# A decoder's selective scan: seven of 32 state products move from VectorE to GpSimd, in a new order of side work

## What was changed

In the slots 1, 5, 9, 13, 17, 21 and 25 of a step the scan writes its states over u in SBUF, and GpSimd, two slots later, multiplies them by C in place; its products have a semaphore of their own. VectorE's side work now runs between a slot's scan and its product, in smaller pieces (`conv`, `best_expert`, `slots_of` and others yield between their instructions). All tables have new values, the two draining steps have tables of their own and spread their PSUM jobs over four banks, and the scaling of `w_xa` moves from step -1 to step 0.

```diff
-        POOL_AT = {"delta1": 6, "delta2": 10, "delta3": 13, "ctx": 15, "scatter": 21, "delta0": 30, "xn": 32}
+        POOL_AT = {"delta1": 4, "delta2": 4.01, "delta3": 11, "scatter": 19, "ctx": 20, "delta0": 31, "xn": 32}
...
+        for s in (NB, NB + 1):
+            last_jobs = sorted(sum(jobs_of[s], []), key=lambda j: FIRST_PART(PE_DRAIN, j))
+            jobs_of[s] = [last_jobs[k::4] for k in range(4)]
...
+        POOLED = tuple(range(1, SLOTS - Q, 4))
+        MADE = SLOTS - len(POOLED)
+        made = lambda s: s + 1 - sum(p <= s for p in POOLED)
+        pooled = lambda s: sum(p <= s for p in POOLED)
+
+        def product_made(eng, b, s):
+
+            if s in POOLED:
+                eng.wait_ge(pooled_ready, b * len(POOLED) + pooled(s))
+            else:
+                need(eng, p_ready, b * MADE + made(s))
...
-        def woven(side, main, scan):
+        def woven(side, main, scan, after=None):
...
                 while due < s + 1:
                     due = next(side, NEVER)
+                if scan and after:
+                    after(s)
...
# ScalarE, main(s)
-                    need(act, p_ready, b * SLOTS + (s + 1 - 2))
+                    if s - 2 in POOLED:
+                        act.wait_ge(scan_done, b * SLOTS + (s - 1))
+                    else:
+                        product_made(act, b, s - 2)
...
# GpSimd, main(s), behind the product for u
+                    if s - 2 in POOLED:
+                        q = (s - 2) % Q
+                        pool.wait_ge(scan_done, b * SLOTS + (s - 1))
+                        nc.gpsimd.tensor_tensor(u[:, (s - 2) % 4], u[:, (s - 2) % 4], bc[:, 1, q * QN:(q + 1) * QN, :], ALU.mult
+                                                ).then_inc(pooled_ready, 1)
...
# VectorE
-                    nc.vector.tensor_tensor_scan(h, h, u_flat[:, s % 4, :], 0.0, ALU.mult, ALU.add).then_inc(scan_done, 1)
+                    states = u_flat[:, s % 4, :] if s in POOLED else h
+                    nc.vector.tensor_tensor_scan(states, h, u_flat[:, s % 4, :], 0.0, ALU.mult, ALU.add).then_inc(scan_done, 1)
+
+                def product(s):
+                    if s in POOLED:
+                        return
+                    q = s % Q
+                    g = b * SLOTS + (s + 1)
+                    h = decays[s % 2]
                     dve.wait_ge(scan_done, g)
                     nc.vector.tensor_tensor(u[:, s % 4], h.rearrange("p (n l) -> p n l", n=QN), bc[:, 1, q * QN:(q + 1) * QN, :],
                                             ALU.mult).then_inc(p_ready, 1)
 
-                woven(side(b, par), main, stages(b)[2])
+                woven(side(b, par), main, stages(b)[2], product)
...
# TensorE, main(s)
-                    pe.wait_ge(p_ready, b * SLOTS + (s + 1))
+                    product_made(pe, b, s)
```

More of the change, by code:

```diff
@@ L225, in build_decoder @@
             "softplus_step", "softplus_ready", "delta_step", "delta_done"))
-        decay_ready, u_ready, scan_done, p_ready, sum_done, y_done = map(sem, (
-            "decay_ready", "u_ready", "scan_done", "p_ready", "sum_done", "y_done"))
+        decay_ready, u_ready, scan_done, p_ready, pooled_ready, sum_done, y_done = map(sem, (
+            "decay_ready", "u_ready", "scan_done", "p_ready", "pooled_ready", "sum_done", "y_done"))
         x_res_loaded, ctx_loaded, ctx_step, ctx_ready = map(sem, ("x_res_loaded", "ctx_loaded", "ctx_step", "ctx_ready"))
@@ L251, in apart @@
             eng.sem_inc(wait_kept, 1)
[L254 to L257, removed]
[5 rows of a table removed]
-        ACT_AT = {"norm2.0": 0, "drop0": 2, "tap0": 2.01, "norm2.1": 3, "tap1": 4, "tap2": 4.01, "tx0": 5, "tx1": 5.01,
[3 rows of a table removed]
-        DVE_AT = {"norm2.1": 1, "conv0": 2, "conv1": 3, "conv2": 3.01, "gate3": 3.02, "best": 6, "mask": 6.01, "conv3": 10,
-                  "res0": 12, "res1": 12.01, "gate0": 14, "corr0": 15, "chance": 16, "slots": 16.01, "corr1": 18,
-                  "patches": 21, "gate1": 24, "corr2": 26, "corr3": 26.01, "gate2": 26.02, "norm2.0": 30}
-        POOL_AT = {"delta1": 6, "delta2": 10, "delta3": 13, "ctx": 15, "scatter": 21, "delta0": 30, "xn": 32}
+        JOB_BANK = {"xi0": 0, "xi1": 1, "xi2": 0, "xi3": 1, "tx0": 1, "tx1": 1, "rt": 0, "rank": 1, "xp": 0, "out0": 0,
+                    "out1": 1, "dt0": 0, "dt1": 0, "dt2": 1, "dt3": 1, "z0": 1, "z1": 0, "z2": 1, "z3": 0, "t0": 1, "t1": 0,
+                    "plug": 1, "ssq": 0, "xatt0": 1, "xatt1": 1}
+        PE_AT = {"xi0.0": 0, "xi0.1": 0.01, "xi1.0": 0.02, "xi1.1": 0.03, "xi2.0": 2, "xi2.1": 2.01, "tx0": 3, "tx1": 3.01,
[5 rows of a table added]
+        ACT_AT = {"norm2.0": 0, "tap0": 3, "tap1": 3.01, "norm2.1": 4, "tap2": 4.01, "tx0": 5, "tx1": 5.01, "tap3": 8,
[3 rows of a table added]
+        DVE_AT = {"norm21.0": 1, "norm21.1": 2, "norm21.2": 3, "conv0.1": 3.01, "conv0.2": 3.02, "conv0.3": 3.03,
[7 rows of a table added]
+        POOL_AT = {"delta1": 4, "delta2": 4.01, "delta3": 11, "scatter": 19, "ctx": 20, "delta0": 31, "xn": 32}
         in_order = lambda names: {name: k for k, name in enumerate(names.split())}
@@ L273, in build_decoder @@
                                dt2 dt3 ssq""")
-        ACT_FIRST = in_order("""w_z tap0 tap1 tap2 tap3 square silu z0 z1 z2 z3 xp sp0 sp1 sp2 sp3 logs skip""")
-        DVE_FIRST = in_order("""conv0 w_xa conv1 conv2 conv3 masks0 masks1 masks2 masks3 masks4 masks5 masks6 masks7 corr0 corr1
-                                corr2 corr3""")
+        ACT_FIRST = in_order("""w_z skip tap0 tap1 tap2 tap3 z0 z1 z2 silu xp square z3 sp0 sp1 sp2 sp3 logs""")
+        DVE_FIRST = in_order("""conv0.1 conv0.2 conv0.3 conv1.1 conv1.2 conv1.3 conv2.1 conv2.2 conv2.3 conv3.1 conv3.2 conv3.3
+                                masks0 masks1 masks2 masks3 masks4 masks5 masks6 masks7 corr0 corr1 corr2 corr3""")
+        PE_DRAIN = in_order("""out0.0 out0.1 tx0 plug out0.2 out0.3 out1.0 out1.1 out1.2 out1.3 tx1 rt t0 rank t1 xatt0.0 xatt0.1
+                               xatt0.2 xatt1.0 xatt1.1 xatt1.2""")
+        ACT_DRAIN = in_order("""norm2.0 drop0 tx0 norm2.1 drop1 sq0 sq1 depool tx1 hx0 t0 hx1 t1 exp""")
+        DVE_DRAIN = in_order("""norm21.0 mask gate3 norm21.1 norm21.2 res0.0 patches res0.1 res0.2 res1.0 res1.1 res1.2 best.0
+                                best.1 best.2 best.3 best.4 chance.0 chance.1 slots.0 slots.1 slots.2 slots.3 norm20.0 norm20.1
+                                norm20.2""")
+        POOL_DRAIN = in_order("""ctx scatter""")
         FIRST_PART = lambda at, job: at[job if job in at else job + ".0"]
@@ L415, in body @@
                             sp.wait_ge(u_ready, b * SLOTS + (SLOTS - Q + q + 1))
-                            sp.wait_ge(p_ready, b * SLOTS + (SLOTS - Q + q + 1))
+                            apart(sp)
+                            product_made(sp, b, SLOTS - Q + q)
                         for w in range(2):
@@ L732, in logarithms @@
                     logs(b)
-                return together(ACT_AT if not first else ACT_FIRST, *(part() for part, there in (
+                return together(ACT_FIRST if first else ACT_DRAIN if not scan and not pre else ACT_AT, *(part() for part, there in (
                     (rows, tail), (routing, tail), (dropped, tail), (taps, pro), (silus, pro or scan), (channels, pro), (steps, pro),
@@ L870, in next_rows @@
                     nc.gpsimd.tensor_tensor(xn, xT, rinv[:, 1:2, :].to_broadcast([P, DC, L]), ALU.mult).then_inc(xn_ready, 1)
-                return together(POOL_AT, *(part() for part, there in (
+                return together(POOL_DRAIN if not scan and not pre else POOL_AT, *(part() for part, there in (
                     (late_steps, scan), (first_steps, pro), (scatter, tail), (context, epi), (next_rows, pre)) if there))
@@ L945, in patch_masks, with moments @@
                                                 ALU.is_equal, ALU.max, accum_out=mask[:, c, b:b + 1]).then_inc(s_mask, 1)
-            def moments(e, k, h, step_of, name):
+            def moments(e, k, h, step_of, name, piece):
+                n = e * 8 + 2 * k
+                yield f"{piece}.1"
                 job_copied(dve, step_of, name)
-                n = e * 8 + 2 * k
                 nc.vector.bn_stats(st[:], r[0:H, h]).then_inc(mv_step, 1)
+                yield f"{piece}.2"
                 dve.wait_ge(mv_step, n + 1)
@@ L956, in layer_norm2 @@
             def layer_norm2(step_of, e, h):
+                yield f"norm2{h}.0"
                 bank, free = job_full(dve, step_of, f"xatt{h}")
@@ L961, in layer_norm2 @@
                 nc.vector.scalar_tensor_tensor(r[0:H, h], r[0:H, h], ln[:, h, 7:8], bank[0:H, 0:D], ALU.mult, ALU.add).then_inc(free, 1)
-                moments(e, 2 + h, h, step_of, f"xatt{h}")
+                yield from moments(e, 2 + h, h, step_of, f"xatt{h}", f"norm2{h}")
             def gated(b, par, j):
@@ L974, in conv @@
                 nxt = b + 1
-                dve.wait_ge(tap_ready, nxt * 4 + (j + 1))
```

(38 more changed lines are left out.)

## What the kernel has to compute

```python
delta = softplus(einsum('blr,dr->bld', dt, dt_proj_w) + dt_proj_b)
deltaA = exp(delta[..., None] * A)                          # decay
deltaBu = delta[..., None] * Bm[:, :, None, :] * xc[..., None]   # u
def step(h, inp):
    dA, dBu, c = inp
    h = dA * h + dBu
    y = einsum('bdn,bn->bd', h, c)                          # product with C, summed over states
    return (h, y)
y = (scan of step over l) + xc * Dp
out = einsum('bld,ed->ble', y * silu(z), out_proj_w)
```

## Baseline

| what | value |
|---|---|
| time, median of 3 runs | 2866.54 us (2864.99 to 2867.36) |
| profiled execution: time, span | 2864.87 us, 2863.1 us |
| TensorE matmul busy in the span | 2575.8 us (90%) |
| VectorE busy | 2266.5 us (79%) |
| ScalarE busy | 1704.4 us (60%) |
| GpSimd busy | 1426.4 us (50%) |

### Its profile

The page is one execution under the profiler, slowest core; times in us unless marked ns, Lnnn a source line. Parts: engine busy times, 40 slices in busy tenths (PEclk is TensorE's granted clock), DMA queues, the critical chain, the costliest instruction groups (busy, mean ns, idle before and its releaser), DMA issues.

```text
span 2863.1 us, 36967 instructions
## 1 busy us (share of the span) xinstructions
PE 2575.8 (90%) x11808; PEld 2143.3 (75%) x11808; DVE 2266.5 (79%) x2456; ACT 1704.4 (60%) x3875; POOL 1426.4 (50%) x868
## 2 busy tenths in 40 slices
PE   4689998989899898989989899998769999999997
PEld 4577877778787776878778787877537888888886
DVE  4899999999999999999999999999933444434442
ACT  2576776867777786767678776767643333233331
POOL 0577667667667766766776766677710100000110
PEclk8799999999999999999999999999978999999999
DMA  7114202022020202212020211202033333343320
GB/s 211 58 39 150 75 17 75 22 74 72 26 82 18 75 17 79 61 38 82 18 74 18 78 52 46 75 17 68 16 124 114 114 117 121 108 139 115 114 101 13
DMA packets 90903, 208.35 MB, mean 73 GB/s; under 512 B 7742, under 2 KB 16574, under 8 KB 90498
## 3 DMA queue, kind: packets, MB, share of 16 engines
q1 hardware_dynamic: 81506, 184.61, 20.7%
q0 software_dynamic: 5120, 14.21, 1.6%
q10 hardware_dynamic: 4096, 7.34, 0.8%
HBM read 176.69 MB, written 29.98 MB: 72 GB/s over the span
## 4 chain that ended last, share of the span: by engine, by line
PE 46%; DVE 25%; issue 15%; POOL 7%; ACT 5%; DMA 1%; SPq 1%; DVEq 0%; POOLq 0%; ACTq 0%
DVE ring L1143 15%; PE ring L1444 12%; PE work L1444 11%; PE work L1277 8%; PE y L1430 7%; POOL arena L884 6%; DVE arena L984 2%; PE work L1256 2%; PE work L1293 2%; DVE arena L1145 2%; ACT ring L748 2%; PE work L1340 1%; DVE arena L944 1%; ACT arena L561 1%; DVE arena L992 1%
## 5 line engine op out<-in xcount | busy, mean ns | idle before, releaser
L884 POOL TENSOR_TENSOR arena<-arena 128x896 f32<-128x896 f32 x512 | 1058.9, 2088 | 581.9 <-PE y L1430 532.3
L1143 DVE TENSOR_TENSOR_SCAN ring<-ring,arena 128x896 f32<-128x896 f32 x512 | 1036.2, 2024 | 27.3 <-ACT ring L748 16.5
L748 ACT ACTIVATE ring<-arena,small 128x224 f32<-128x224 f32 x2048 | 794.5, 436 | 298.1 <-DVE arena L1145 297.6
L1430 PE MATMUL y<-arena,cst_sb 128*128 128x224 f32 x4096 | 868.9, 362 | 105.7 <-DVE arena L1145 105.7
L1430 PEld LDWEIGHTS y<-arena,cst_sb 128*128 128x128 f32 x4096 | 780.1, 194 | 166.2 <-DVE arena L1145 128.7
L1145 DVE TENSOR_TENSOR arena<-ring,arena 128x896 f32<-128x896 f32 x512 | 558.8, 1091 | 17.6
L1256 PE MATMUL work<-arena 128*128 128x224 f32 x1984 | 400.3, 358 | 52.9 <-DVE arena L984 47.1
L1256 PEld LDWEIGHTS work<-arena 128*128 128x128 f32 x1984 | 380.6, 193 | 61.0 <-DVE arena L984 52.6
L1200 DVE SCALAR_TENSOR_TENSOR hidden_lo<-work,hidden_hi 128x448 fp32r<-128x448 f32 x128 | 80.0, 625 | 387.9 <-ACT hidden_hi L788 387.9
L897 POOL DMA_INDIRECT out<-res,ids x32 | 42.7, 1333 | 670.1 <-DVE mst L1185 645.2
L788 ACT ACTIVATE hidden_hi<-work 128x448 fp32r<-128x448 f32 x128 | 69.7, 544 | 422.0 <-PE work L1444 422.0
(11 more groups left out here) (151 smaller groups left out, 2936.3 us busy)
## 6 DMA issues: line engine op xcount, KB each, us to landing
weights<-in_w SPq DMA_DIRECT2D x64, 1024.0 KB, 7.1
arena<-bc_rows SPq DMA_DIRECT2D x128, 448.0 KB, 4.5
arena<-in_ctx SPq DMA_DIRECT2D x16, 896.0 KB, 9.2
expert_rows<-x2e SPq DMA_DIRECT2D x1, 7224.0 KB, 31.9
xrow<-expert_rows SPq DMA_DIRECT2D x8, 903.0 KB, 11.1
arena<-in_xT SPq DMA_DIRECT2D x16, 448.0 KB, 9.5
arena<-in_x SPq DMA_DIRECT2D x16, 448.0 KB, 3.6
out<-arena ACTq DMA_DIRECT2D x32, 224.0 KB, 2.4
```

What stands on the lines that cost most here:

```text
L748: last = nc.scalar.activation(decays[s % 2][:, i * L:(i + 1) * L], delta[:, k, :], ACT.Exp, scale=a_neg[:, n:n + 1])
L884: nc.gpsimd.tensor_tensor(u[:, s % 4], dx[:, k:k + 1, :].to_broadcast([P, QN, L]), bc[:, 0, q * QN:(q + 1) * QN, :], ALU.mult).then_inc(u_ ...
L1143: nc.vector.tensor_tensor_scan(h, h, u_flat[:, s % 4, :], 0.0, ALU.mult, ALU.add).then_inc(scan_done, 1)
L1430: last = nc.tensor.matmul(o, ident, u[:, s % 4, i, :], start=False, stop=(q == Q - 1 and i == QN - 1))
```

## Measured

Run time went down by 4.3%.

The changed kernel takes 2742.40 us (median of 4 runs, 2735.68 to 2746.64) beside 2866.51 us, a ratio of 0.9565 (95% interval 0.9546 to 0.9585): 124 us faster. The forecast was 2788 us between 2755 and 2832 us: the direction was right, the gain was more than half as large again as forecast, and the time lies outside the range. The profiled execution took 2746.64 us, the longest of the four, so the spans differ by 118.3 us only.

The account below looks back on a forecast made before the run. The prediction took VectorE to bound the scan stage, with the limit passing to TensorE. It summed 74 us from 16 scan steps and 5 us from the drain to 2788 us, between 2755 and 2832.

Parts of the forecast that it names:

- the one that put the new order at 5 us: Side work and drain: VectorE's new orders mostly move work; the drain before the experts may give a few us, taken as 5.
- the term for the products: Scan stage: seven products per step leave VectorE, 60% of 7.6 us counted as real, 74 us over 16 steps.
- VectorE sets the pace, TensorE stands close behind and takes over the limit: Scan stage: VectorE 117.7 us per step, TensorE 113.4; after the change VectorE about 110.1, TensorE unchanged and limiting.
- The scan keeps its time, a product on GpSimd costs 2.088 us, and the two engines do not slow each other: Scan stage: scan stays 2.02 us; seven GpSimd products of 2.088 us add 14.6 us per step, without mutual slowing.
- 60% of the 7.6 us per step: Scan stage: the share of VectorE's saved product time counted as real, a step of 118.6 us, 74 us in 16 steps.
- a GpSimd product come 1.0 us later than VectorE's: Scan stage: TensorE waits in line for products, and one from GpSimd arrives 1.0 us later than VectorE's would.
- The forecast's strongest case for slower: Scan loop: every GpSimd product holds it up 2.088 us; a step gains 14.6, loses 7.6; about 2978 us; slower had chance 0.09.
- The new orders mostly move VectorE's other work: VectorE's side work: the new orders mostly move it.
- The drain: forecast 5 us: Drain before the experts, TensorE busy 49.2 of 80 us: own order and four banks give a few us, taken as 5.
- The base step of 123.2 us: Scan stage: the time between two passes of the chain at the same place, taken as the step of 32 slots.
- the gain of 4.6 us per step: Scan stage: the step falls to 118.6 us, 4.6 us less, from counting 60% of 7.6 us as real.

## Afterwards

### Why the prediction was wrong in size

The main cause of the 124 us is the new order of the engines' side work, start and drain included: without any product on GpSimd it took 2786.7 us, 81 us less than before. The seven products per step taken off VectorE gave the other 44 us, and only on the new one of the two orders: both together took 2742.4 us, while GpSimd's products in the old order took 2942.4 us, 75 us more than before. The step of the forecast that failed is the one that put the new order at 5 us, all of it in the drain; the term for the products was too large, which hid a part of the miss.

- **VectorE sets the pace, TensorE stands close behind and takes over the limit: right.** With both changes TensorE is busy 1644.66 of 1700 us in the scan stage, VectorE 1569.68, and TensorE's share of the chain rose from 46% to 65%.
- **The scan keeps its time, a product on GpSimd costs 2.088 us, and the two engines do not slow each other: right.** The scan took 2015 to 2023 ns and the product 2085 ns.
- **60% of the 7.6 us per step is real, 74 us in all: the term was too large, and it hid a condition.** On the new order the products gave 44 us, 36% of 16 times 7.6. VectorE did lose its time (117.2 us per step without pooling, 109.5 with it: busy share times mean step), but TensorE's 114.8 us lie under a step of 118.6 us. In the old order they gave a loss: the forecast let a GpSimd product come 1.0 us later than VectorE's, but GpSimd made delta ahead of a product whose scan was done, TensorE stood still up to 4.2 us for one, and such waits came to 111.7 us in the stretch from 200 to 1900 us. Moving only delta's three pieces brought that kernel to 2864.6 us, back to no difference. The forecast's strongest case for slower, every product holding up the loop (2978 us), was thus close to what the old order did.
- **The new orders mostly move VectorE's other work: wrong, and the largest miss.** Without any product on GpSimd the new order shortened the scan stage from 1980.1 to 1930.2 us, and its mean step from 125.2 to 121.6 us. TensorE's waits for products fell from 70.0 to 10.6 us. VectorE's own time per step fell from 120.1 to 117.2 us: a product that waits for its scan starts 2.06 us after the scan's start (1000.56 to 1002.62 us), while an instruction that needs nothing of the scan starts after 1.93 us (two scans in a row, 84.39 and 86.31 us, 1.92), so side work between the two hides the wait. In that kernel 276 of 448 scans between 200 and 1900 us have side work right behind them, about 20 per step; at 0.13 us each this is, as an estimate, 2.6 of the 2.9 us. With this side work put back behind the product, the changed kernel took 2770.0 us, 27.6 us more, and VectorE's own time per step rose from 109.5 to 111.2 us.
- **The start: left out of the sum.** In the kernel before, VectorE waited 26.8 us for a DMA ahead of scaling `w_xa`, and three convolutions and 29 us of masks stood behind it in its queue. The diff took that scaling out of the start; with it put back the kernel took 2765.0 us, 22.6 us more and inside the forecast range, and the first scan moved from 81.3 to 101.8 us. The forecast had no term for this.
- **The drain: forecast 5 us, measured 8.6 us** in the trace (65.1 to 56.5 us). It was not tried alone.
- **The base step of 123.2 us was one step, not the mean.** The mean was 125.2 us. That the forecast of 118.6 us per step met the measured 118.6 is luck: the base was 2.0 us too short, and the gain of 4.6 us per step was 2.0 us short of the measured 6.6.

What stays open: the old order with the seven products on GpSimd and delta moved took 2864.6 us and the changed kernel 2742.4. Between 200 and 1900 us TensorE waited 68.8 us for products in the former (30.1 of it for VectorE's) and 10.6 us in the latter. Of these 122 us, start, drain and the place of the side work account for about 59 (22.6, 8.6, 27.6); which of the other new places of TensorE's, ScalarE's and VectorE's work give the remaining 63 us was not separated. What the place of the side work is worth is measured (27.6 us); that the 0.13 us hidden behind it explain this is worked out from the traces, and not shown by a run of its own.

### What to carry to other kernels

When a task moves to an engine with idle time, ask what stands ahead of it in that engine's queue at the moment its input is ready: in the old order the 3.8 us of delta ahead of it cost 75 us, and with delta moved away the product brought neither gain nor loss. Sum up a diff by all stages that it touches: a single instruction group that waits for a late DMA in an in-order queue (26.8 us here) can outweigh a stage's careful arithmetic. With two engines more than 90% busy, the order in which they feed each other can be worth as much as work taken from one of them: here 50 us of the scan stage against 44 us.

### What the runs showed of the hardware that was not expected

On VectorE a product that waits for the scan before it starts 0.13 us later than an instruction that does not: scan to dependent product is 2.06 us, scan to independent scan 1.92 to 1.93 us. So a product taken off VectorE can save more than its 1.09 us: from scan to scan it is 3.08 us where the product runs on VectorE with nothing between (81.31 to 84.39 us) and 1.92 us where it does not (84.39 to 86.31 us).
